# One matrix for queries and keys, and a new order of the work, in an attention and FP4 feed-forward layer

## The chip, the cores and the metric

The kernel runs on one core of one Trainium2 chip. The metric is the device time of one launch in microseconds (us). The kernel before takes 207.02 us (median of 3 runs, 206.89 to 207.2).

The engines of the core each work through their own list of instructions in order: TensorE (matrix products and transposes into PSUM), VectorE, ScalarE (functions of one input with a scale and a bias per partition), GpSimd, and SyncE, which here issues transfers. They wait for each other by semaphores.

## The reference, cut to what matters

One layer over x of 2048 rows by 128 columns, all fp32.

```python
x = x + attn(layernorm(x))
x = x + ffn(layernorm(x))

# attn
q = x @ Wq.T + bq ; k = x @ Wk.T + bk ; v = x @ Wv.T + bv
qk = q @ k.T                                           # 2048 x 2048
theta = 0.5 + 0.2*sigmoid(qk) + 0.15*tanh(qk) + 0.1*relu(qk)
out = softmax(theta) @ v
return out @ Wo.T + bo

# ffn: every operand is rounded to FP4 by blocks of 16
gate = fp4(x) @ fp4(w_gate).T ; y = fp4(x) @ fp4(w_up).T    # 352 columns
return fp4(silu(gate) * y) @ fp4(w_down).T
```

The inputs have biases that are not zero. The layer norms have no scale and no bias of their own.

## The kernel before, in words

**Tiles.** The 2048 rows are 16 row tiles of 128 (`NT`), numbered i. x is loaded in four pieces of four tiles. For the first norm the tiles go in pairs q = 0 to 7: two tiles have their statistics taken on VectorE (`statistics`), GpSimd raises the variances to the power -0.5 (`inverse_deviations`), then either VectorE normalizes the pair (`normalize` at L747) or, for the pairs in `NORM_ACT = (5, 7)`, ScalarE does (L436), after VectorE has worked out the product of mean and reciprocal deviation (`shift`).

**Queries, keys, values.** TensorE transposes the normalized tiles (`row_transposes`), ScalarE copies each group of four tiles to `xnT` (`evacuate_rows`). `projection(kind, g, b)` makes the keys or the queries of group g, 128 x 512, by an fp32 product that the hardware runs as two matmuls. ScalarE adds the bias and rounds to fp16 (`evacuate_projection`, L447), VectorE takes the rest that the rounding left (`remainder`, L754). The scores need three fp16 products (high by high, low by high, high by low). Wv and Wo are multiplied into one matrix (`value_weights`); the values' bias is sent through Wo by a product of its own (`value_bias`) and added to bo (`output_bias`), and GpSimd adds that to the residual rows (`residual_row`).

**One row tile of attention.** The scores of tile i come in two halves of 1024 keys, `scores_half(i, h)`, each in two banks of PSUM. ScalarE makes `half_score_tanh`, `score_tanh` and `rectify` (L473, L476, L479), 128 x 1024 each. VectorE makes `tanh_sum` (L822), `theta`, which adds the relu and takes the running maximum (L835), and `below_maximum` (L842). TensorE transposes the result in quarters (`transposes`, L1351), ScalarE takes the exponential (L485), TensorE multiplies by the values (`values`, L1363). The scores of a half may overwrite their banks once `theta` of the tile before has read them.

**The rest of a tile.** VectorE divides, adds the residual, takes the statistics of the second norm; GpSimd raises to the power -0.5 (`inverse_deviation`, L331); VectorE normalizes (`normalize2`, L876). Quantizing goes step by step (`STEPS`): in one step stand the normalized row i and the hidden row i - 2. It uses block maxima, scales and reciprocals on VectorE (L899, L907, L913), the division on GpSimd (L336), the magnitudes on ScalarE (L508), the rounding on VectorE (L918, L924), the multiplication on GpSimd (L344). TensorE transposes (`ffn_transposes`), ScalarE copies, TensorE makes `gate`, `up` and later `down`. The last steps, 16 and 18, are partly done on VectorE alone.

**Order.** No planner runs in the kernel: the order of each engine's calls is written out by hand, one list for each engine, with a loop over the steady tiles (`for j in range(6, 10)`). `idle_products` are products into an unused bank that keep TensorE busy where it would wait.

**Loads.** SyncE issues four pieces of x, three biases, bo, and the feed-forward weights. ScalarE issues Wk, Wq, Wo and Wv ahead of its first work.

## Time and profile before

| | |
|---|---|
| median of three runs | 207.02 us |
| profiled execution, its own time | 207.02 us |
| its span, from first to last instruction | 205.0 us |
| TensorE busy (matmul) | 196.7 us, 96%, 1370 instructions |
| VectorE busy | 188.8 us, 92%, 436 instructions |
| ScalarE busy | 162.7 us, 79%, 244 instructions |
| GpSimd busy | 68.6 us, 33%, 89 instructions |
| mean granted TensorE clock | 0.999 of 2.4 GHz |

Busy time is the time in which at least one instruction of an engine is under way; instructions of one engine overlap a little, so the sum of durations is above it. Outside the span lie 2.0 us of the execution's own time.

### The profile page before, as it was taken

Reading aid. Unit: us, or ns where it says so; the run is one execution under the profiler, and the core shown is the slowest. Engines: PE = TensorE matmul, PEld = TensorE weight load, DVE = VectorE, ACT = ScalarE, POOL = GpSimd, SP = SyncE. Lnnn points to the kernel's source line nnn. Section 1 sums busy time; section 2 is a strip of 40 time slices with the busy share of each in tenths; the row PEclk is TensorE's granted clock in tenths of the full one; section 3 lists DMA queues with packets and bytes.
Section 4 is the critical chain, followed back from the end, with each engine's and each line's share of the span. In section 5 each row is a group of like instructions: output and inputs, shape, how many; then the busy total and the mean of one; then the engine's idle time right before and its main releaser. Section 6 shows DMA issues by size and latency. Waiting matters only on the chain.

```text
span 205.0 us, 4039 instructions
## 1 busy us (share of the span) xinstructions
PE 196.7 (96%) x1370; PEld 159.1 (78%) x1370; DVE 188.8 (92%) x436; ACT 162.7 (79%) x244; POOL 68.6 (33%) x89
## 2 busy tenths in 40 slices
PE   7899989999999999999999999999999999999794
PEld 7845668687888887787878888878787879897683
DVE  0999999999999999999999999999999999989781
ACT  2179999999999998989898998889997898543220
POOL 1553555014273405050414112513231543244310
PEclk9999999999999999999999999999999999999999
DMA  5700000000000000000000000000000000000000
GB/s 144 220 11 2 3 0 0 5 0 0 3 0 0 2 3 0 0 17 1 14 0 16 2 0 16 13 0 16 0 13 3 3 0 16 0 13 26 23 18 26
DMA packets 4921, 3.21 MB, mean 16 GB/s; under 512 B 870, under 2 KB 4390, under 8 KB 4902
## 3 DMA queue, kind: packets, MB, share of 16 engines
q1 hardware_dynamic: 4326, 2.71, 4.6%
q10 hardware_dynamic: 576, 0.26, 0.5%
q8 instruction: 11, 0.18, 0.4%
q14 instruction: 8, 0.07, 0.1%
HBM read 1.92 MB, written 1.05 MB: 14 GB/s over the span
## 4 chain that ended last, share of the span: by engine, by line
PE 76%; DVE 14%; issue 3%; ACT 3%; DMA 2%; POOL 1%; DVEq 0%; ACTq 0%; POOLq 0%
PE ps L1363 25%; PE ps L1344 19%; PE ps L1351 13%; PE ps L1392 5%; PE ps L1374 4%; PE ps L1382 3%; PE ps L1402 3%; DMA x_sb<-in_L_attn_x_dram 2%; PE ps L1287 2%; DVE xn L747 1%; DVE ub L835 1%; DVE stats L729 1%; DVE qsc L899 1%; PE ps L1308 1%; ACT ps L479 1%
## 5 line engine op out<-in xcount | busy, mean ns | idle before, releaser
L1363 PE MATMUL ps<-vo,probT 128*128 128x129 f32 x512 | 67.7, 275 | 0.0
L1363 PEld LDWEIGHTS ps<-vo,probT 128*128 128x128 f32 x512 | 63.5, 192 | 4.0 <-issue 0.7
L485 ACT ACTIVATE probT<-ps 128x512 f32<-128x512 f32 x64 | 38.1, 609 | 7.8 <-PE ps L1351 7.3
L822 DVE SCALAR_TENSOR_TENSOR th<-th 128x1024 f32<-128x1024 f32 x32 | 39.0, 1217 | 0.1
L1351 PE MATMUL ps<-ident,ub 128*128 128x128 f32 x256 | 36.8, 273 | 0.3 <-ACT probT L485 0.3
L473 ACT ACTIVATE th<-ps 128x1024 f32<-128x1024 f32 x32 | 33.1, 1036 | 2.1 <-PE ps L1344 2.0
L336 POOL TENSOR_TENSOR qv<-qsrc,qsc 128x480 f32<-128x480 f32 (+2 forms) x17 | 16.4, 965 | 54.9 <-DVE qsc L913 54.9
L1351 PEld LDWEIGHTS ps<-ident,ub 128*128 128x128 f32 x256 | 30.0, 141 | 4.9 <-issue 0.5
L479 ACT ACTIVATE ps<-ps 128x1024 f32<-128x1024 f32 x32 | 33.6, 1050 | 0.0
L476 ACT ACTIVATE th<-ps 128x1024 f32<-128x1024 f32 x32 | 33.3, 1042 | 0.0
L331 POOL TENSOR_TENSOR rs<-ve,minus_half 128x1 f32<-128x1 f32 x16 | 14.0, 877 | 31.1 <-DVE ve L869 31.1
L344 POOL TENSOR_TENSOR qdst<-qv,qsc 128x480 f32<-128x480 f32 (+2 forms) x17 | 16.4, 967 | 22.7 <-DVE qv L924 22.7
L835 DVE CUSTOM_DVE_ANT_0 ub<-ps,th,rmax 128x1024 f32<-128x1024 f32 x16 | 20.4, 1278 | 0.2
L835 DVE CUSTOM_DVE_ANT_0 ub<-ps,th 128x1024 f32<-128x1024 f32 x16 | 19.4, 1213 | 0.4 <-ACT ps L479 0.2
L1344 PE MATMUL ps<-kT_hi,qT_hi 128*128 128x512 f16 x64 | 19.1, 379 | 0.7 <-DVE rmax L835 0.7
L842 DVE TENSOR_SCALAR ub<-ub,rmax 128x2048 f32<-128x2048 f32 x15 | 19.2, 1280 | 0.1
L1344 PE MATMUL ps<-kT_hi,qT_lo 128*128 128x512 f16 x64 | 19.0, 379 | 0.0
L1344 PE MATMUL ps<-kT_lo,qT_hi 128*128 128x512 f16 x64 | 19.0, 379 | 0.0
L1411 PE MATMUL ps<-ident 128*128 128x128 f32 x104 | 15.4, 309 | 1.5 <-POOL ident L287 1.5
L1411 PEld LDWEIGHTS ps<-ident 128*128 128x128 f32 x104 | 14.8, 224 | 1.9 <-POOL ident L287 1.5
L518 ACT COPY ffT<-ps 128x512 f32<-128x512 f32 (+2 forms) x19 | 10.1, 534 | 7.5 <-PE ps L1402 7.5
L508 ACT ACTIVATE qm<-qv 128x480 f32<-128x480 f32 (+2 forms) x19 | 10.3, 541 | 6.4 <-POOL qv L336 3.4
(96 smaller groups left out, 290.5 us busy)
## 6 DMA issues: line engine op xcount, KB each, us to landing
x_sb<-in_L_attn_x_dram SPq DMA_DIRECT2D x4, 256.0 KB, 4.9
out_dram<-xbo SPq DMA_DIRECT2D x16, 64.0 KB, 1.7
wgu_in<-in_L_ffn_w_gate_dram SPq DMA_DIRECT2D x1, 176.0 KB
wgu_in<-in_L_ffn_w_up_dram SPq DMA_DIRECT2D x1, 176.0 KB
wd_in<-in_L_ffn_w_down_dram SPq DMA_DIRECT2D x1, 176.0 KB, 5.8
w_in<-in_L_attn_Wk_dram ACTq DMA_DIRECT2D x1, 64.0 KB, 3.9
w_in<-in_L_attn_Wq_dram ACTq DMA_DIRECT2D x1, 64.0 KB, 4.7
w_in<-in_L_attn_Wo_dram ACTq DMA_DIRECT2D x1, 64.0 KB, 5.0
```

What stands on the lines that cost most here:

```text
L336: nc.gpsimd.tensor_tensor(blocks(qv[:, n % 2, c]), blocks(qsrc[:, n % 2, c]), over(scales_of(n)[:, 2, :]), ALU.mult).then_inc(s_v, 1)
L473: nc.scalar.activation(th1[:, i % 2, half(h)], scores[h], ACT.Tanh, scale=0.5)
L476: nc.scalar.activation(th2[:, i % 2, half(h)], scores[h], ACT.Tanh).then_inc(s_tanh[h], 1)
L479: nc.scalar.activation(scores[h], scores[h], ACT.Relu).then_inc(s_relu[h], 1)
L485: nc.scalar.activation(probT[:, i % 2, bank_cols(g)], ps[:, b, :], ACT.Exp, scale=0.1).then_inc(s_exp[g], 1)
L822: nc.vector.scalar_tensor_tensor(out=t, in0=th2[:, i % 2, half(h)], scalar=1.5, in1=t, op0=ALU.mult, op1=ALU.add).then_inc(s_sum[h], 1)
L835: nc.vector.tensor_tensor_reduce(out=ub[:, i % 2, half(h)], in0=scores[h], in1=th1[:, i % 2, half(h)], scale=1.0, scalar=start, op0=ALU.ad ...
L842: nc.vector.tensor_scalar(t, t, rmax[:, i % 2, 1:2], None, ALU.subtract).then_inc(s_below, 1)
L1344: ins = nc.tensor.matmul(scores[h][:, c], q[:, cols], k[:, kc], start=first, stop=last)
L1351: ins = nc.tensor.transpose(ps[:, b, (t % 4) * P:(t % 4 + 1) * P], ub[:, i % 2, t * P:(t + 1) * P], ident[:, :])
L1363: ins = nc.tensor.matmul(ps_pv, probT[:, i % 2, t * P:(t + 1) * P], vo[:, t, 0:VC], start=t == 0, stop=t == NT - 1)
L1411: nc.tensor.matmul(ps[:, b, 0:P], ident[:, :], ident[:, :], start=True, stop=True)
```

## The change

What it does:

- Wq and Wk are multiplied into one matrix. With mean-centred weights `wc = (sum of a weight row and its bias) / 128 - w`, the rows minus one, `xn - 1`, give `wc (xn - 1) = -(w xn + bias)`, since a normalized row sums to zero. So `(xn - 1)` itself serves as query, and `wcq` times `wck` times `(xn - 1)` as key, biases included. The projections of the queries, their evacuations and VectorE's remainders of them go. GpSimd rounds the rows to fp16 (`query_rows`) and takes the rest (`query_remainders`).
- The same for Wv, with Wo negated in its evacuation: `value_bias`, `value_bias_columns` and `output_bias` go, and `residual_row` waits for bo and x alone.
- ScalarE makes the centred weights: `weight_means`, `centred_weights`, three each. It subtracts one in `evacuate_rows`.
- The second norm moves to ScalarE; GpSimd makes minus mean times reciprocal deviation in two instructions (`minus_mean`).
- `NORM_ACT` is (1, 3, 4, 5, 6, 7).
- SyncE loads x pieces 0 and 1, Wv, bv, bo and the feed-forward weights. ScalarE issues Wk, bk, Wq, bq, Wo, then x pieces 2 and 3.
- The order of every engine's list is another one.

The diff, its core:

```diff
-    NORM_ACT = (5, 7)
+    NORM_ACT = (1, 3, 4, 5, 6, 7)
...
-            for c in range(4):
+            for c in range(2):
                 sp.dma_start(x_sb[:, 4 * c:4 * c + 4, :], x_rows[:, 4 * c:4 * c + 4, :]).then_inc(s_xin[c], 16)
-            for n, b in enumerate((bk, bq, bv)):
-                sp.dma_start(bias_col[:, n:n + 1], b.rearrange("(p a) -> p a", a=1)).then_inc(s_bias, 16)
+            sp.dma_start(w_in[:, 2, 0:D], Wv).then_inc(s_w["v"], 16)
+            sp.dma_start(w_in[:, 2, D:D + 1], bv.rearrange("(p a) -> p a", a=1)).then_inc(s_w["v"], 16)
...
             def residual_row(i):
-                pool.wait_ge(s_bo2, 1)
+                pool.wait_ge(s_bo, 16)
+                pool.wait_ge(s_xin[i // 4], 16)
                 nc.gpsimd.tensor_tensor(xbo[:, i, :], x_sb[:, i, :], bo_rows[:, :], ALU.add).then_inc(s_xbo, 1)
+
+            def query_rows(g):
+                pool.wait_ge(s_out["x"], g + 1)
+                nc.gpsimd.tensor_copy(qT_hi[:, bank_cols(g)], xnT[:, bank_cols(g)]).then_inc(s_qhi, 1)
+
+            def query_remainders(g):
+                pool.wait_ge(s_qhi, g + 1)
+                nc.gpsimd.tensor_tensor(qT_lo[:, bank_cols(g)], xnT[:, bank_cols(g)], qT_hi[:, bank_cols(g)],
+                                        ALU.subtract).then_inc(s_rest["q"], 1)
...
+            def minus_mean(i):
+                pool.wait_ge(s_rs, i + 1)
+                nc.gpsimd.tensor_tensor(shift2[:, 0:1], mv2[:, 0:1], rs2[:, :], ALU.mult).then_inc(s_shift, 1)
+                pool.wait_ge(s_shift, 2 * i + 1)
+                nc.gpsimd.tensor_tensor(shift2[:, 1:2], zero_col[:, :], shift2[:, 0:1],
+                                        ALU.subtract).then_inc(s_shift, 1)
...
-            for n, w in enumerate((Wk, Wq, Wo, Wv)):
-                act.dma_start(w_in[:, n, :], w).then_inc(s_w, 16)
+            for a, (kind, w, bias) in enumerate((("k", Wk, bk), ("q", Wq, bq))):
+                act.dma_start(w_in[:, a, 0:D], w).then_inc(s_w[kind], 16)
+                act.dma_start(w_in[:, a, D:D + 1], bias.rearrange("(p a) -> p a", a=1)).then_inc(s_w[kind], 16)
+            act.dma_start(w_in[:, 3, 0:D], Wo).then_inc(s_w["o"], 16)
+            for c in range(2, 4):
+                act.dma_start(x_sb[:, 4 * c:4 * c + 4, :], x_rows[:, 4 * c:4 * c + 4, :]).then_inc(s_xin[c], 16)
...
+            def weight_means(kind):
+                act.wait_ge(s_w[kind], 32)
+                a = ("k", "q", "v").index(kind)
+                nc.scalar.activation(w_scaled[:, a, 0:D + 1], w_in[:, a, 0:D + 1], ACT.Identity, scale=1.0 / D,
+                                     accum_out=w_mean[:, a:a + 1]).then_inc(s_wmean[kind], 1)
+
+            def centred_weights(kind):
+                act.wait_ge(s_wmean[kind], 1)
+                a = ("k", "q", "v").index(kind)
+                nc.scalar.activation(wc[:, a, :], w_in[:, a, 0:D], ACT.Identity, bias=w_mean[:, a:a + 1],
+                                     scale=-1.0).then_inc(s_wc[kind], 1)
...
+            def normalize2(i):
+                n = step_of_rows(i)
+                act.wait_ge(s_shift, 2 * i + 2)
+                wait(act, *scaled(last_rows(n)))
+                nc.scalar.activation(qsrc[:, n % 2, 0:D], xbo[:, i, :], ACT.Identity, bias=shift2[:, 1:2],
+                                     scale=rs2[:, :]).then_inc(s_nm, 1)
...
+            def weight_product(b):
+                claim(b, s_out["qk"], 1)
+                pe.wait_ge(s_wc["k"], 1)
+                pe.wait_ge(s_wc["q"], 1)
+                nc.tensor.matmul(ps[:, b, 0:D], wc[:, 0, :], wc[:, 1, :], start=True, stop=True).then_inc(s_mm["qk"], 1)
```

The new lists, where the prediction speaks of them. ScalarE, from its first work to the relu of (0, 1):

```python
weight_means("k"); centred_weights("k"); weight_means("q"); evacuate_weights(7); centred_weights("q")
weight_means("v"); normalize(0, 1); centred_weights("v"); evacuate_product(5); evacuate_rows(0, 4)
normalize(1, 1); normalize(2, 0); evacuate_rows(1, 6); evacuate_projection(0, 7); normalize(2, 1)
evacuate_wvo(6); evacuate_projection(1, 1); normalize(3, 0); normalize(3, 1); evacuate_rows(2, 2)
evacuate_values(0, 6); half_score_tanh(0, 0); evacuate_rows(3, 3); evacuate_projection(2, 4)
score_tanh(0, 0); evacuate_projection(3, 5); rectify(0, 0); evacuate_values(1, 7)
gate_up_magnitudes(); half_score_tanh(0, 1); score_tanh(0, 1); rectify(0, 1)
```

VectorE at the start, and GpSimd after the reciprocal deviations:

```python
statistics(0, 0); statistics(0, 1); statistics(1, 0); normalize(0, 0); shift(0, 1); statistics(1, 1)
statistics(2, 0); normalize(1, 0); shift(1, 1); statistics(2, 1); shift(2, 0); statistics(3, 0)
shift(2, 1); statistics(3, 1); gate_up_maxima(); shift(3, 0); shift(3, 1); remainder(0, 7); remainder(1, 1)
# GpSimd
query_rows(0); query_remainders(0); query_rows(1); query_remainders(1); divide_down()
residual_row(1); residual_row(2); divide_gate_up(0); divide_gate_up(1)
```

The loop of ScalarE and that of GpSimd over the steady tiles:

```python
for j in range(6, 10):
    score_tanh(j, 0); magnitudes(j - 4); rectify(j, 0); exponential(j - 1, 0, 4); half_score_tanh(j, 1)
    score_tanh(j, 1); exponential(j - 1, 2, 4); rectify(j, 1); normalize2(j - 3); evacuate_ffn(j - 4, 4)
    exponential(j - 1, 1, 5); half_score_tanh(j + 1, 0); half_tanh(j - 4); exponential(j - 1, 3, 5)
for j in range(6, 10):
    fp4_rows(j - 4); minus_mean(j - 3); scaled_rows(j - 3); inverse_deviation(j - 2)
```

TensorE's loop now runs `values(j - 3, ...)`, `up(j - 6)` and `gate(j - 5)` beside `scores_half(j, ...)`; before it ran `values(j - 2, ...)`, `gate(j - 4)` and `up(j - 4)` beside `scores_half(j, 1)` and `scores_half(j + 1, 0)`.

## Rows read from the trace of the kernel before

**Rows 1.** Busy time by stage: us, then each engine with its instructions, clock, DMA
```profile
20.00:25.00 5.00, 5.00 (x30) 3.10 (x30) 4.81 (x9) 4.82 (x6) 3.14 (x4) 1.00 0.02 3
...
40.00:50.00 10.00, 10.00 (x68) 7.39 (x67) 9.91 (x24) 10.00 (x16) 1.99 (x5) 1.00 0.00 1
...
90.00:100.00 10.00, 10.00 (x74) 8.19 (x73) 9.85 (x21) 8.92 (x14) 2.94 (x3) 1.00 0.03 8
...
180.00:190.00 10.00, 9.67 (x67) 8.08 (x65) 9.06 (x27) 3.85 (x8) 4.31 (x5) 1.00 0.07 20
```

**Rows 2.** Chain that ended last: start in us, us, engine and line
```profile
27.18 1.19 DVE ub L835
...
28.44 1.47 PE ps L1344 x6
...
47.13 0.86 PE ps L1287 x2
```

**Rows 3.** Instructions by form: busy us, mean ns of one, idle before and releaser
```profile
L1287 PE MATMUL ps<-xnT,wT 128*128 128x512 f32 x16 | 8.3, 599 | 0.0
...
L876 DVE TENSOR_SCALAR qsrc<-xbo,mv,rs 128x128 f32<-128x128 f32 x16 | 5.6, 352 | 1.1 <-POOL rs L331 1.1
...
L754 DVE SCALAR_TENSOR_TENSOR qT_lo<-ps,bias_col,qT_hi 128x512 f16<-128x512 f32 x4 | 3.0, 745 | 0.0
...
L307 POOL TENSOR_TENSOR wgu_q<-wgu_in,wgu_s 88x512 f32<-88x512 f32 x2 | 2.1, 1057 | 3.9 <-DVE wgu_s L782 3.9
...
L436 ACT ACTIVATE xn<-x_sb,nmr,rstd 128x128 f32<-128x128 f32 x4 | 1.8, 486 | 0.2 <-DVE nmr L740 0.2
...
L452 ACT COPY wvoT<-ps 128x128 f32<-128x128 f32 x1 | 0.2, 243 | 0.0
```

**Rows 4.** Timeline of TensorE, first scores: start us, us, instructions
```profile
16.80 0.59 PE L1344 MATMUL ps<-kT_hi,qT_hi 128*128 128x512 f16 x2
```

**Rows 5.** Timeline of ScalarE in the first rows
```profile
18.29 1.02 ACT L473 ACTIVATE th<-ps 128x1024 f32<-128x1024 f32 x1 [0.43 <-PE ps L1344]
...
21.46 1.02 ACT L479 ACTIVATE ps<-ps 128x1024 f32<-128x1024 f32 x1
...
25.16 0.68 ACT L447 ACTIVATE qT_hi<-ps,bias_col 128x512 f16<-128x512 f32 x1
25.73 1.02 ACT L479 ACTIVATE ps<-ps 128x1024 f32<-128x1024 f32 x1
26.67 1.02 ACT L473 ACTIVATE th<-ps 128x1024 f32<-128x1024 f32 x1
...
54.10 1.06 ACT L479 ACTIVATE ps<-ps 128x1024 f32<-128x1024 f32 x1
```

**Rows 6.** Timeline of VectorE at the start
```profile
4.72 0.49 DVE L729 BATCH_NORM_STATS2 stats<-x_sb 128x6 f32<-128x128 f32 x2 [4.72 <-DMA x_sb<-in_L_attn_x_dram]
...
5.53 0.48 DVE L729 BATCH_NORM_STATS2 stats<-x_sb 128x6 f32<-128x128 f32 x2
...
13.93 0.17 DVE L734 TENSOR_SCALAR mv<-mv 128x2 f32<-128x2 f32 x1
...
16.57 1.20 DVE L770 TENSOR_REDUCE wgu_s<-wgu_in 88x64 f32<-88x1024 f32 x1
```

**Rows 7.** What reads and writes x: count, shortest/median/longest ns, first and last start
```profile
L302 POOL TENSOR_TENSOR xbo<-x_sb,bo_rows x16: 451/456/1432, 20.9 to 66.8; 128x128 f32<-128x128 f32 x16
...
L270 SPq DMA_DIRECT2D x_sb<-in_L_attn_x_dram x4: 382/426/432, 0.7 to 2.1; - x4
...
DMA to landing us min/median/max: 4.0/4.9/5.6
```

**Rows 8.** The line of the second norm's reciprocal deviation, same columns
```profile
L331 POOL TENSOR_TENSOR rs<-ve,minus_half x16: 548/892/1461, 42.6 to 186.4; 128x1 f32<-128x1 f32 x16
```

**Rows 9.** Timeline of VectorE near the end
```profile
187.46 0.34 DVE L876 TENSOR_SCALAR qsrc<-xbo,mv,rs 128x128 f32<-128x128 f32 x1
...
188.12 0.23 DVE L899 TENSOR_REDUCE qsc<-qsrc 128x8 f32<-128x128 f32 x1
```

More of the change, by code:

```diff
@@ L1462, in _ @@
             values(1, 2)
-            projection("q", 3, 7)
+            transposes(2, 2, 4)
             values(1, 3)
@@ L1510, in _ @@
+                up(j - 6)
+                values(j - 3, 1)
+                transposes(j - 2, 2, 4)
+                values(j - 3, 2)
+                scores_half(j, 0)
+                ffn_transposes(j - 5, 4)
+                transposes(j - 2, 1, 5)
+                values(j - 3, 3)
+                gate(j - 5)
+                transposes(j - 2, 3, 5)
                 if j >= 7:
                     down(j - 7)
-                transposes(j - 1, 2, 4)
+                scores_half(j, 1)
+                transposes(j - 1, 0, 4)
@@ L1514, in _ @@
+            values(7, 0)
+            up(4)
+            values(7, 1)
+            transposes(8, 2, 4)
+            values(7, 2)
+            scores_half(10, 0)
+            ffn_transposes(5, 4)
+            transposes(8, 1, 5)
+            values(7, 3)
+            gate(5)
+            transposes(8, 3, 5)
+            scores_half(10, 1)
             values(8, 0)
-            transposes(8, 3, 5)
+            up(5)
+            transposes(9, 0, 4)
             down(3)
             values(8, 1)
+            scores_half(11, 0)
@@ L1554, in _ @@
+            values(10, 3)
             transposes(11, 1, 5)
-            transposes(11, 2, 4)
+            ffn_transposes(8, 4)
+            scores_half(13, 1)
+            gate(8)
             values(11, 0)
@@ L1605, in _ @@
             up(12)
+            transposes(15, 2, 2)
             transposes(15, 1, 1)
             values(15, 0)
-            transposes(15, 2, 2)
+            down(9)
             values(15, 1)
```

869 lines of the change are left out of this document (421 added, 448 removed).

## The prediction

> **What bounds the kernel now.** I read the busy time by stage first, then the chain of waits, then each engine's timeline around the first rows, last the end. The reader is to see in the stage table [rows 1] that TensorE is busy 10.00 of every 10 us from 40 us on and through the middle, that VectorE (9.91, later 9.85) is never far behind it, and that ScalarE is at 10.00 in 40 to 50 us but only 8.92 in 90 to 100 us: the first rows are tight on three engines, the steady rows on TensorE with VectorE just behind. Between 180 and 190 us TensorE drops to 9.67 and ScalarE to 3.85: there the last row's chain runs, one step at a time. So a microsecond of TensorE work taken out after about 28 us shortens the span, if the other two keep up; ahead of that, what counts is when the first scores, and the first tanh, start. The chain says the same [rows 2]: at 27.18 us VectorE's sum and maximum of the first row's second half (1.19 us) lets go the scores of 28.44 us, and from there the chain stays almost wholly on TensorE; the query projection at 47.13 us stands in it with 0.86 us.
>
> **Part by part. TensorE.** Four of the eight projections go. By form they are sixteen half matmuls of 599 ns each [rows 3], two to a projection, and one projection holds the engine 0.86 us [rows 2]. Query projection 0 and 1, the bias product of the values and the seven idle products lie ahead of 28.44 us, in a stretch set by others; projections 2 and 3 lie in the saturated stretch: 2 x 0.86 = 1.72 us gained there. The one product Wq by Wk that is added (128 x 128, two quarter-size matmuls) is done before the first rows arrive in the transposes, cost nothing; uncovered it would be about 0.2 us.
>
> **The start.** The first scores stand at 16.80 us, the tanh of their first half at 18.29, its relu at 21.46 [rows 4, 5]. In the new order VectorE keeps two of the eight pairs of the first norm and does all statistics first. A pair of norms costs it 2 x 0.25 = 0.5 us in its timeline (342 ns each, overlapping), so its last statistics, now ending 13.93 + 0.17 = 14.1 us [rows 6], end 6 pairs x 0.5 = 3.0 us earlier, less about 0.5 of small shifts and waits for the last x pieces, and then it has the 1.20 us reduction of the gate weights [rows 6] ahead of the last shifts: the last shift comes at about 13.8 us. ScalarE does six pairs instead of two; two of its norms take 2 x 0.39 = 0.8 us (486 ns each, the next starting about 0.1 us before the end) [rows 3]. Counting its queue from the shift of pair 3 on (evacuation of rows 0.5, pair 0.8, pair 0.8, rows 0.5, keys 0.58, pair 0.8, wvo 0.24, keys 0.58, pair 0.8, pair 0.8, rows 0.5, values 0.5) from 9.8 us gives 9.8 + 7.4 = 17.2 us for the first tanh, 1.1 us sooner than 18.29. The six new passes over the weights cost about 0.24 us each (the 128 x 128 copy [rows 3]), 1.4 us, between about 6 and 9 us; what hides them is that ScalarE waits there for transposes anyway; uncovered they would be in the path in full, but then only as far as the rows are late. Between the first tanh and its relu the queue holds 0.9 + 0.5 + 0.58 + 0.9 + 0.58 = 3.5 us, against 3.17 now: relu at 20.7, 0.8 us sooner. The relu of the second half (25.73 now, with a query evacuation at 25.16, 0.57 us, in the queue ahead of it [rows 5]) has the first relu 0.94 (the pitch from 25.73 to 26.67 [rows 5]), values 0.48, gate weights 0.94 and two tanh of 0.91 ahead of it, 4.2 us: 24.9, and the second tanh of that half is ready at 24.9 as well; the VectorE sum then takes 1.15, the maximum 1.2: the scores that now wait until 28.44 start at 27.3. That is 1.1 us.
>
> **The transfers.** x pieces 2 and 3 go behind five issues on ScalarE's queue. Four issues begin between 0.7 and 2.1 us [rows 7], one each 0.47, so piece 2 is issued near 0.7 + 5 x 0.47 = 3.1 us instead of 1.7 and lands, at the median 4.9 and at most 5.6 us of the trace [rows 7], between 8.0 and 8.7 us. VectorE begins at 4.72 us and has a pair of statistics each 0.81 us [rows 6], so it wants that piece at 4.7 + 4 x 0.81 + 0.6 = 8.5 us. Nothing to 0.2 us is lost; a landing late by 1 us would cost the start up to 1 us. The weights' biases are small transfers behind these and are wanted by 7 us only for passes that have cover.
>
> **Queries on GpSimd.** The fp16 part and its rest are two passes of 128 x 512 for each of four groups. No row has that; the nearest is the 88 x 512 multiply of 1057 ns [rows 3]. From below, an even pass would be as the 128 x 128 add at its quickest, 451 ns [rows 7]; from above, the same add once took 1432 ns, so 1057 + 980 = 2.0 us. I take 1.06. The last reciprocal deviation ends about 13.3, so the first queries are ready at 13.3 + 2.1 = 15.4 us, ahead of the keys' remainder at about 15.3 to 15.5: no loss against 16.80. Then gate and down weights queue: 2.1 + 0.8 + 0.9 + 2.1 = 5.9, to 21.3 us, and ScalarE's magnitudes ask for them at 22.1.
> The 128 x 128 add that takes 451 ns at its quickest and 1432 ns at its slowest shows that the same GpSimd instruction can be held up by 0.98 us [rows 7]. By the Trainium skill (GPSIMD Engine Reference, Key points), GpSimd shares its SBUF interfaces with VectorE and contends with VectorE instructions that have two SBUF inputs; the tanh sum is such an instruction, so the trace's spread agrees, and the rule speaks against moving work to GpSimd. By that rule the conversions before the first tanh sum would go undisturbed, while the small products of the second norm would each be stretched when they meet a tanh sum.
>
> **VectorE and ScalarE in the rows.** VectorE loses the second norm, 352 ns [rows 3] with about 0.26 us of the engine, and four query remainders of 745 ns [rows 3], 0.66 us of the engine. ScalarE loses four query evacuations (0.58) and gets sixteen norms of about 0.44. In steady rows ScalarE goes from 8.92 per 10 us, 9.1 per row of 10.2 us, to 9.5: 0.7 us of slack a row, so hidden. In rows 0 to 4 there is none. From the relu of (0,0) to that of (4,0), at 54.10 us [rows 5], its queue loses 3 x 0.58 of queries, 0.37 of small quantizing work moved behind, and 0.34 of waits, and gains values 0.48, one exponential 0.48 and one norm 0.40: net 1.1 us less, so ScalarE is 0.8 + 1.1 = 1.9 us ahead at (4,0), and TensorE by itself 1.1 + 1.72 = 2.8. The new order also asks the scores of row 5 about 1.3 us of TensorE work earlier (gate, up go behind them). There are some 1.8 us now between the maximum of (4,0) and those scores, and 0.3 us between relu and maximum: 0.8 us of it is left over, so ScalarE allows 2.7. I take 2.7 as what the saturated stretch gains.
>
> **The wait that is added.** ScalarE waits for a reciprocal (548 ns at its quickest, 1461 at its slowest [rows 8]), then two tiny GpSimd products. No row has them: from below nothing, since the reciprocal before them may end under a tanh sum in any case; from above two times the quickest reciprocal, 1.1 us. I take 0.7, nearer to the reciprocal, the one row of a single column on that engine. Behind that norm on ScalarE stand the feed-forward evacuation and an exponential, for which TensorE waits. In the loop the norm is put after the second relu, some 3.7 us after the relu that starts the maximum next to its variance, and the chain needs 0.9 + 1.0 + 0.7 = 2.6: covered. At the end it isn't: the last row's norm now starts at 187.46 and the reduction behind it at 188.12 [rows 9]. The reciprocal ends about 0.5 us ahead of that norm; with 0.7 more on GpSimd and 0.44 on ScalarE in place of 0.34 the reduction starts at 188.2 to 188.4: 0.1 to 0.3 us late, and the same for row 14. The idle products that are moved fill gaps. I take 0.3 us lost.
>
> **Sum.** 2.7 - 0.3 = 2.4 us. The profiled execution has a span of 205.0 us in 207.02 us, equal to the median 207.02: 207.0 - 2.4 = 204.6 us.
>
> **Rivals.**
> A, ScalarE sets more of the start: its queue begins late (bias columns or x piece 2 about 1 us late) and the 0.8 us of leftover are not there. Speaks for it: 10.00 busy at 40 to 50 us. Then only 2.4 - 1.3 = 1.1 is gained: 205.9. Chance 0.16.
> B, more is gained: the start goes by VectorE, whose work up to row 3 falls by 3 us, and the end loses nothing: 1.3 + 1.72 + 1.0 = 4.0, 203.0. Against: ScalarE's queue as counted. Chance 0.14.
> C, the other side: the new wait in ScalarE's queue becomes the bound of the rows. The chain variance, reciprocal, products, norm is late by w a row, because tanh sums hold up two or three of the small GpSimd instructions by up to 0.98 us each [rows 7, 8]. ScalarE then needs 9.5 + w of 10.2: it decides from w = 0.7, eats the whole gain at 0.7 + 2.4/12 = 0.9 over 12 rows, and at w = 1.0 gives 204.6 + 12 x 0.3 = 208.2. Against it: 1.1 us of cover in the loop. Chance 0.13.
> D, the change of queries does not come off: conversions on GpSimd take 2.0 us each, the first scores come at 17.4 instead of 15.5, the weights at 25.1 instead of 21.3, so ScalarE's magnitudes stand 3 us: 207.6. For it: the spread in [rows 7]; against: no tanh sum runs at 13 to 18 us. Chance 0.09.
> My forecast, 204.6, has 0.48, with 203.6 to 205.7 of its own.
>
> **Numbers.** A change under 0.2% (0.4 us) cannot be told from none here. Faster: the forecast, B, nearly all of A: 0.76. Within 0.2%: the low ends of C and D and the rest of A: 0.08. Slower: C, D: 0.16. Range 202.9 to 207.5.
>
> **What would show it.** The first scores near 15.5 and the first tanh near 17.2 us; the scores of the second half of row 1 near 27.3; TensorE at 10.00 from there, four projections of 0.86 in place of eight; ScalarE 9.3 to 9.5 per 10 us in the middle, with no wait at the second norm; the last reduction 0.1 to 0.3 us later against its variance. Wrong would be: idle TensorE in the middle, ScalarE waiting for GpSimd, conversions of 2 us, or statistics waiting for x.

## The result, and the profile after

The changed kernel takes 211.71 us (median of four executions, 209.79 to 212.03), the kernel before beside it 206.95 us (206.85 to 207.20): the ratio is 1.02, with a 95% interval of 1.0133 to 1.0266. Slower by about 2%, where 1.2% faster was forecast. The profiled execution took 209.79 us, with a span of 207.7 us. Two more executions gave 209.50 and 212.03 us. Medians below are over all executions of a kernel; ratios leave out those at a lower clock that lie more than 1.5% above the fastest, so the two can differ.

The stages, by the same view as [rows 1] (us of the stretch, then TensorE, its weight loads, VectorE, ScalarE and GpSimd, then TensorE's granted clock, the DMA share and GB/s):

```profile
5.00:10.00 5.00, 3.23 (x25) 2.85 (x24) 3.54 (x23) 2.12 (x9) 2.82 (x4) 1.00 0.80 176
10.00:15.00 5.00, 3.14 (x10) 1.72 (x11) 3.39 (x22) 4.16 (x12) 1.65 (x3) 0.73 0.28 74
15.00:20.00 5.00, 4.18 (x22) 2.49 (x21) 4.30 (x10) 4.13 (x11) 4.74 (x7) 0.93 0.00 2
20.00:25.00 5.00, 4.16 (x21) 2.31 (x18) 2.95 (x9) 5.00 (x9) 3.72 (x6) 1.00 0.01 2
...
40.00:50.00 10.00, 9.93 (x75) 7.74 (x73) 9.76 (x16) 9.87 (x15) 2.56 (x5) 1.00 0.01 2
...
90.00:100.00 10.00, 10.00 (x74) 8.28 (x73) 9.82 (x21) 9.60 (x16) 3.95 (x6) 1.00 0.03 9
```

The middle is as forecast: TensorE at 10.00, ScalarE at 9.60. What is new lies in front. In the two stretches between 5 and 15 us VectorE is busy only 3.54 and 3.39 of 5 us, and from 10 to 15 us TensorE's granted clock is 0.73, which is an average over its two levels, 2.4 and 1.2 GHz. VectorE's timeline, beside [rows 6] (start, us; in brackets the idle time before and what ended it):

```profile
4.77 0.49 DVE L828 BATCH_NORM_STATS2 stats<-x_sb 128x6 f32<-128x128 f32 x2 [4.77 <-DMA x_sb<-in_L_attn_x_dram]
...
11.51 0.48 DVE L828 BATCH_NORM_STATS2 stats<-x_sb 128x6 f32<-128x128 f32 x2 [2.83 <-DMA x_sb<-in_L_attn_x_dram]
...
25.15 1.67 DVE L907 SCALAR_TENSOR_TENSOR th<-th 128x1024 f32<-128x1024 f32 x1
```

VectorE has used up the first two pieces of x at 8.7 us and waits 2.83 us for the third. The transfers, by operation (KB each, median us from issue to landing), beside the 4.9 us of [rows 7]:

```profile
x_sb<-in_L_attn_x_dram SPq DMA_DIRECT2D x2, 256.0 KB, 4.2
x_sb<-in_L_attn_x_dram ACTq DMA_DIRECT2D x2, 256.0 KB, 8.6
...
w_in<-in_L_attn_Wo_dram ACTq DMA_DIRECT2D x1, 64.0 KB, 6.6
```

TensorE's timeline, beside [rows 4], shows the rest: it waits 1.39 us for Wo, its first key projection (two matmuls) takes 1.91 us at the lower clock, the next one 1.02, and the first scores stand at 19.42 us in place of 16.80.

```profile
9.28 0.33 PE L1337 MATMUL ps<-ident,w_in 128*128 128x128 f32 x1 [1.39 <-DMA w_in<-in_L_attn_Wo_dram]
...
13.46 1.91 PE L1350 MATMUL ps<-xnT,qkT 128*128 128x512 f32 x2
...
16.90 1.02 PE L1350 MATMUL ps<-xnT,qkT 128*128 128x512 f32 x2
...
19.42 0.59 PE L1401 MATMUL ps<-kT_hi,qT_hi 128*128 128x512 f16 x2
```

ScalarE's timeline, beside [rows 5]: the first tanh at 21.03 in place of 18.29 us, its relu at 24.39 in place of 21.46.

```profile
21.03 1.03 ACT L544 ACTIVATE th<-ps 128x1024 f32<-128x1024 f32 x1
...
24.39 1.03 ACT L550 ACTIVATE ps<-ps 128x1024 f32<-128x1024 f32 x1
```

One sum tells where the loss is. From the first scores to the last result the kernel before takes 202.92 - 16.80 = 186.1 us, the changed one 205.59 - 19.42 = 186.2 us. So the whole loss of 2.6 to 2.8 us between these two executions stands ahead of the first scores, and the part behind them, which by the forecast should have gained (TensorE's two query projections alone are 1.72 us), gained nothing. The experiments are about these two halves.

### The profile page after: what moved, and what is told of

Read it like the earlier page. It is cut to its first block, busy times and chain, and to the rows that moved or that the text cites. A ratio compares the mean times of both kernels' runs of the same rounds, so it can differ in the third digit from the quotient of the medians.

```text
span 207.7 us, 4045 instructions
## 1 busy us (share of the span) xinstructions
PE 192.8 (93%) x1340; PEld 155.2 (75%) x1340; DVE 183.0 (88%) x410; ACT 171.5 (83%) x274; POOL 83.4 (40%) x131
## 4 chain that ended last, share of the span: by engine, by line
PE 57%; DVE 7%; POOL 3%; issue 3%; ACT 1%; POOLq 0%; ACTq 0%; DVEq 0%
PE ps L1420 20%; PE ps L1401 14%; PE ps L1408 9%; PE ps L1449 4%; PE ps L1431 3%; PE ps L1439 3%; PE ps L1459 3%; DVE qv L1003 1%; DVE th L907 1%; POOL qdst L375 1%; DVE qv L997 1%; POOL rs L354 1%; DVE ga L960 1%; DVE ub L920 1%; ACT probT L556 1%
## 5 line engine op out<-in xcount | busy, mean ns | idle before, releaser
L907 DVE SCALAR_TENSOR_TENSOR th<-th 128x1024 f32<-128x1024 f32 x32 | 39.5, 1233 | 1.5 <-ACT th L547 1.5
L1408 PE MATMUL ps<-ident,ub 128*128 128x128 f32 x256 | 37.7, 273 | 1.0 <-ACT probT L556 1.0
L367 POOL TENSOR_TENSOR qv<-qsrc,qsc 128x480 f32<-128x480 f32 (+2 forms) x17 | 17.2, 1012 | 31.9 <-DVE qsc L992 31.9
L375 POOL TENSOR_TENSOR qdst<-qv,qsc 128x480 f32<-128x480 f32 (+2 forms) x17 | 17.4, 1021 | 23.3 <-DVE qv L1003 23.3
L354 POOL TENSOR_TENSOR rs<-ve,minus_half 128x1 f32<-128x1 f32 x16 | 10.1, 630 | 33.2 <-DVE ve L956 33.2
L1449 PE MATMUL ps<-wdT,ffT 128*128 128x128 f32 (+1 forms) x96 | 13.5, 276 | 0.3 <-ACT ffT L597 0.2
L1468 PE MATMUL ps<-ident 128*128 128x128 f32 x84 | 12.3, 307 | 1.5 <-POOL ident L297 1.5
L1431 PE MATMUL ps<-wguT,ffT 128*128 128x352 f32 x32 | 12.6, 476 | 1.0 <-ACT ffT L597 0.9
```

The source lines that it names most:

```text
L375: nc.gpsimd.tensor_tensor(blocks(qdst[:, n % 2, c]), blocks(qv[:, n % 2, c]), over(scales_of(n)[:, 1, :]), ALU.mult).then_inc(s_xhq, 1)
L907: nc.vector.scalar_tensor_tensor(out=t, in0=th2[:, i % 2, half(h)], scalar=1.5, in1=t, op0=ALU.mult, op1=ALU.add).then_inc(s_sum[h], 1)
L1408: ins = nc.tensor.transpose(ps[:, b, (t % 4) * P:(t % 4 + 1) * P], ub[:, i % 2, t * P:(t + 1) * P], ident[:, :])
L1449: ins = nc.tensor.matmul(ps_dn, ffT[0:m, n % 2, D + t * P:D + (t + 1) * P], wdT[0:m, t, :], start=t == 0, stop=t == 2)
```

## The experiments

The theory after reading the trace: (1) the feed-forward weights, now issued at 3.06 us beside x, make x pieces 2 and 3 and Wo late; (2) TensorE, waiting for them, loses its clock; (3) something else, in VectorE or ScalarE, bounds the first rows. The rivals: the move of the loads as such is harmless and the slow part is the new start, or the new wait of ScalarE. In what follows "full clock" is an execution whose mean granted clock is 0.998 or more; in the others it is 0.975 to 0.992. The chip changes between some of the experiments. The kernel before ran at full clock in every execution beside the experiments, from 206.76 to 207.43 us.

| kernel (executions) | at full clock | clock lower |
|---|---|---|
| changed kernel (6) | 1: 209.50 | 5: 209.79 to 212.03 |
| loads back (10) | 5: 207.12 to 208.92 | 5: 209.96 to 210.93 |
| feed-forward weights wait, three chips (21) | 15: 206.51 to 208.84 | 6: 209.84 to 211.09 |
| same, GpSimd gated, two chips (20) | 18: 206.24 to 207.16 | 2: 208.75, 209.66 |
| same, and six idle products (11) | 11: 206.24 to 207.10 | none |
| weights wait, 27 idle products (10) | 10: 206.94 to 209.65 | none |
| same, GpSimd gated (11) | 11: 206.57 to 207.98 | none |
| changed kernel, GpSimd gated (5) | 1: 207.95 | 4: 209.07 to 212.08 |

**The loads, from both sides.** One kernel is the changed one with the four pieces of x first on SyncE's queue, as before, and the weights on ScalarE's:

```diff
-            for c in range(2):
+            for c in range(4):
                 sp.dma_start(x_sb[:, 4 * c:4 * c + 4, :], x_rows[:, 4 * c:4 * c + 4, :]).then_inc(s_xin[c], 16)
-            sp.dma_start(w_in[:, 2, 0:D], Wv).then_inc(s_w["v"], 16)
...
-            for c in range(2, 4):
-                act.dma_start(x_sb[:, 4 * c:4 * c + 4, :], x_rows[:, 4 * c:4 * c + 4, :]).then_inc(s_xin[c], 16)
+            act.dma_start(w_in[:, 2, 0:D], Wv).then_inc(s_w["v"], 16)
```

> The changed kernel with the order of its loads put back: all four x pieces on SyncE's queue first, Wk, bk, Wq, bq, Wo, Wv on ScalarE's, then bv, bo and the feed-forward weights on SyncE's. Theory T (the late x pieces are the whole loss): VectorE no longer waits 2.83 us for the third piece, the first scores come at 15.5 to 16.5 instead of 19.42, the scores of (1,1) near 28.0 instead of 31.64, TensorE's clock stays up in 10 to 15 us, and the time is 204.5 to 206.5. Rival R1 (ScalarE sets the rows now, and the end waits at the second norm): the start comes earlier but the time stays at 207.5 or above, slower than before.

Measured: 209.44 us (207.12 to 210.93), ratio 1.0072 (1.003 to 1.0115). No wait for x but the first; first scores at 17.03 us in a profile of 207.54 us. The start came near to what I expected, the time did not: even at full clock no execution is below 207.12 us, so the late x pieces are not the whole loss, and in half of the executions the clock is low although x is in time. The other is the kernel before with x pieces 2 and 3 behind the four weights on ScalarE's queue:

> The kernel before with only the new places of x pieces 2 and 3: on ScalarE's queue behind Wk, Wq, Wo and Wv. Theory T: the third piece lands near 11.0 to 11.5 us where VectorE asks for it at 9.7 us, so VectorE waits 1.5 to 2 us and the time is 208.3 to 209.2. Rival R1, the loads matter little by themselves: within 0.4 us of before, 206.6 to 207.4.

Measured: 206.86 us, ratio 0.9995 (0.9985 to 1.0004), no wait for x: my expectation missed. There x pieces 2 and 3 are issued from 2.62 us on, the feed-forward weights from 3.53; the pieces land 6.3 us after their issue, still before VectorE, which is slower to get there, wants them. So moving x pieces to the other queue costs nothing by itself.

**The feed-forward weights, made to wait.** One line in the changed kernel:

```diff
+            sp.wait_ge(s_xin[2], 16)
             for a, w in enumerate((w_gate, w_up)):
                 sp.dma_start(wgu_in[:, WT * a:WT * a + WT, :],
```

> The changed kernel with one wait more on SyncE: the feed-forward weights are issued only when x piece 2 has landed. Tells why the piece is late. Theory S (shared transfer time): the 0.53 MB of feed-forward weights, issued at 3.06 us beside piece 2, slow it; without them it lands near 8 us instead of 11.5 and VectorE's statistics do not wait for x. Rival Q (place on the queue alone): it lands at 10.5 or later all the same.

> The kernel of the look with the waiting feed-forward weights (206.51 us), run again in rounds. Its profiled execution has first scores at 16.20 us, 0.6 sooner than before, and ends 0.6 sooner. Theory T (the late x pieces explain the loss, and the clock at the start the spread): runs at full clock 206.4 to 206.6, others 1 to 3 us above them, median 206.5 to 209. Rival: the wait also steadies the clock and all runs lie within 0.5 us of 206.5.

Measured: 206.51 us in the first execution; then, in ten more, 208.32 us (206.93 to 210.91), ratio 1.0035 (1.0002 to 1.0068). At full clock these ten reach up to 208.38, above the 206.6 I had set. What waits for x, in the trace of the first execution (the view of one tile):

```profile
L481 ACTq DMA_DIRECT2D x_sb<-in_L_attn_x_dram x2: 452/452/453, 3.1 to 3.6; - x2
its engine sat idle before it (us, times) until:
  DMA x_sb<-in_L_attn_x_dram: 4.8, 1
```

The two pieces are issued at 3.1 and 3.6 us as in the changed kernel, land 5.4 us later instead of 8.6 (5.7 and 5.9 in two other traces of kernels with this wait), and VectorE waits once, at the start. The weights' bytes beside x were the cause. The first scores stand at 16.20 us. By the Trainium skill (DMA: Bandwidth & Descriptors, Issuing engines are not separate DMA queues), issuing on several engines saves the issue time alone, since the transfers run on the same DMA engines; the 8.6 against 5.4 us agree.

**The clock.** The same kernel spread over 4 us. A first try filled the changed kernel's start with 14 idle products:

> The changed kernel with fourteen idle products more in TensorE's gaps at the start: six ahead of Wo's transpose, three ahead of the product of the weights, five after the second transposes of rows. Theory C (the clock): the granted clock of 0.73 in 10 to 15 us comes from TensorE standing idle; with the gaps filled it stays at 1.00, the first key projection takes 0.86 us instead of 1.9, and the runs near 211.7 come down to 209.5 or less. Rival: the clock is a result and costs nothing on the path: the median stays within 0.4 us of 211.7 or the fill delays transposes and the time rises.

Measured: 210.35 us (209.43 to 210.40), ratio 1.0153 (1.0131 to 1.0176); the clock still fell in three of four executions, so with x late these products were not enough, and VectorE still waited 2.92 us for x. Next, 27 idle products in TensorE's gaps from 8 to 31 us with the weights waiting:

```diff
+            idle_products(4, 3)
             weight_transposes(7)
+            idle_products(3, 3)
             weight_product(5)
...
+            idle_products(3, 3)
             projection(0, 7)
```

> The same with 27 idle products more in TensorE's gaps between 8 and 31 us (4, 3, 3, 3, 2, 2, 6 and 4). Theory C: the spread of the new kernels comes from TensorE's clock falling after its gaps; with them filled all runs lie within 0.5 us of each other, at 206.3 to 207.2. Rival: the spread stays, some runs 2 us or more above the quickest.

Measured: 208.63 us (206.94 to 209.65), ratio 1.0078 (1.0044 to 1.0112). No execution lost the clock, but the spread of 0.5 us that I expected did not come; there are two groups at full clock: five at 206.94 to 207.77, five at 209.50 to 209.65. So the clock is one thing and there is another of 2 us. In the stage table, 10 to 20 us, of the kernel without fills in an execution of 210 us and more:

```profile
10.00:15.00 5.00, 3.28 (x12) 1.57 (x11) 4.63 (x23) 4.21 (x11) 3.95 (x7) 0.72 0.43 108
15.00:20.00 5.00, 5.00 (x20) 3.46 (x20) 2.90 (x9) 3.62 (x9) 2.85 (x4) 0.60 0.00 0
```

and with the fills:

```profile
10.00:15.00 5.00, 4.60 (x28) 3.26 (x28) 4.72 (x24) 4.91 (x13) 3.89 (x7) 1.00 0.45 110
15.00:20.00 5.00, 4.96 (x30) 3.22 (x28) 3.81 (x9) 4.96 (x11) 3.65 (x5) 1.00 0.00 0
```

TensorE's busy 5.00 at a clock of 0.60 is the same work taking longer, not more work.

**Which engine holds the first rows?** Three of the four evacuations of the values went from ScalarE to VectorE:

> The waiting kernel with three of the four evacuations of values (0.48 us each) taken from ScalarE and given to VectorE, where it waits 1.09 us for a tanh. Theory A (ScalarE bounds the first rows, and so the 1.72 us taken from TensorE turns into idle time there): the relu of row 4, first half, comes 0.8 to 1.4 us sooner than 53.25, and the time at full clock falls by as much, to 205.1 to 205.8. Rival V (VectorE's chain of tanh sum and maximum bounds them): the time stays within 0.3 us of 206.5 or rises.

Measured: 208.14 us (207.78 to 208.53), ratio 1.0053 (1.0034 to 1.0073), and from the first scores to the last result 204.10 - 16.94 = 187.2 us, 1.1 more. Less work on ScalarE and more on VectorE is worse, as the rival V had it. Then the second norm went back to VectorE, as `tensor_scalar` right ahead of the block maxima, without `minus_mean`:

> The waiting kernel with the second norm back on VectorE, right before each block maximum, and without the two small GpSimd products. Theory N (the second norm on ScalarE costs at the end, 0.3 us by my prediction): the time falls by 0.2 to 0.6 us. Rival S (it relieves VectorE and is worth having): the time rises by 0.5 us or more, since VectorE loses 0.26 us a row in rows where it is at 9.7 of 10 us.

Measured: 211.27 us (210.65 to 211.91), ratio 1.0204 (1.0171 to 1.0238). It is much slower, so the new norm on ScalarE isn't the fault. Its trace also showed a candidate for the other 2 us. VectorE's first tanh sum, and GpSimd's timeline beside it:

```profile
22.04 3.91 DVE L882 SCALAR_TENSOR_TENSOR th<-th 128x1024 f32<-128x1024 f32 x1
```

```profile
21.48 0.61 POOL L321 CAST qT_hi<-xnT 128x512 f16<-128x512 f32 x1
22.05 0.45 POOL L316 TENSOR_TENSOR xbo<-x_sb,bo_rows 128x128 f32<-128x128 f32 x1
22.47 1.16 POOL L325 TENSOR_TENSOR qT_lo<-xnT,qT_hi 128x512 f16<-128x512 f32 x1
23.58 1.28 POOL L316 TENSOR_TENSOR xbo<-x_sb,bo_rows 128x128 f32<-128x128 f32 x3
```

The sum, 1.22 us elsewhere, takes 3.91 us and ends at 25.95, which is 1.1 us after GpSimd's last add at 24.86. It begins 0.01 us ahead of GpSimd's add of 22.05. In the 206.51 us execution it begins 0.08 us ahead of that add:

```profile
21.93 1.22 DVE L908 SCALAR_TENSOR_TENSOR th<-th 128x1024 f32<-128x1024 f32 x1
```

```profile
22.01 1.45 POOL L316 TENSOR_TENSOR xbo<-x_sb,bo_rows 128x128 f32<-128x128 f32 x1
```

There the add takes 1.45 us and the sum its 1.22. So less than a tenth of a microsecond decides which of the two is held, and when it is the sum, it can be held until GpSimd's unbroken run of instructions is over. In the changed kernel's profile it is between the two: the sum begins with a conversion, takes 1.67 us (above), and the add behind that conversion takes 1.43. From the first scores to the last result the kernel with the norm back on VectorE takes 207.99 - 16.30 = 191.7 us, 5.6 above 186.1. The hold is 1.5 of them: VectorE's second sum begins 27.26 - 16.30 = 11.0 us after the first scores, in the 206.51 us execution 25.62 - 16.20 = 9.4 (VectorE had stood idle for 1.1 us ahead of it there, which takes up the rest of the 2.7). The other 4.1 come in the rows behind, with the second norm on VectorE. In two profiles of the waiting kernel, both with the clock low before 20 us, the sum took 2.95 and 3.09 us, and from the first scores to the last result it was 186.7 and 186.8: a hold of 1.7 and 1.9 us cost 0.6 and 0.7 there. In the values' experiment the first tanh sum took 1.30 us, so I put its 1.1 us down to VectorE's added work.

**GpSimd gated.** Two waits keep GpSimd off until VectorE's first sums are done; each stands ahead of work that nobody wants soon:

```diff
+            pool.wait_ge(s_sum[0], 1)
             query_rows(2)
             residual_row(3)
             query_remainders(2)
+            pool.wait_ge(s_sum[1], 1)
             residual_row(4)
```

With the 27 idle products, and without them:

> The changed kernel with the feed-forward weights behind the third x piece, 27 idle products in TensorE's gaps from 8 to 31 us, and two more waits on GpSimd: the third group's query rounding waits for VectorE's first tanh sum (first half), and the residual add of row 4 for that of the second half. H (GpSimd's unbroken run of conversions and adds holds VectorE's first tanh sum back, and this makes the second level at full clock): the first tanh sum takes 1.2 to 1.3 us, all runs lie at 206.3 to 207.4 us and none at 208.2 to 209.7. Rival (the level at 209.5 at full clock comes from something else, such as the fills): the runs still fall into two groups near 207.3 and 209.6. A third way: GpSimd, held back by the waits, brings weights or queries late, and all runs lie 0.5 to 1 us higher than 206.9.

> The same without the 27 idle products. H together with the clock: runs with the clock granted in full (0.998 and above) lie at 206.3 to 207.2 us, runs with a clock of 0.984 to 0.992 near 209 to 210, and none between at full clock. If the fills are worth nothing, it has the same distribution as the kernel with them.

Measured: 207.32 us (206.57 to 207.98) with and 206.62 us (206.24 to 206.96) without the products, all at full clock; ratios 1.0011 (1.0 to 1.0022) and 0.9985 (0.9976 to 0.9994). The group at 209.5 is gone; 207.98 is above the 207.4 I had set. The 27 products cost 0.7 us; in the profile with them the first ones end at 9.7 us and push Wo's transpose from 8.0 to 9.6. This was another chip, so ungated and gated ran once more on one chip, with a third kernel, the changed one with the gates alone:

> The changed kernel with the feed-forward weights behind the third x piece, nothing else, on the same chip as the next one. H (GpSimd's unbroken run holds VectorE's first tanh sum, and the clock falls in some executions, on any chip): 206.5 to 211, with at least a third of the runs above 208. Rival C (the spread belonged to the chip): all runs at 206.2 to 207.2, like the kernel with GpSimd's two waits.

> The same with GpSimd's two waits for VectorE's first tanh sums. H: 206.2 to 207.0 with the clock in full; where the clock is 0.984 to 0.992, 208.5 to 209.5. Rival C: the same distribution as the kernel without the waits, whatever it is on this chip. Against the kernel before: 0.1 to 0.25% faster.

> The changed kernel with GpSimd's two waits alone, the feed-forward weights still issued beside x. H: the first tanh sum takes 1.2 to 1.3 us, but the first scores still stand at 18.5 to 19.5 us, 2.3 to 3 us later than with the loads put right, and the time is 209 to 210 us. Rival (the late x pieces cost little, the loss was GpSimd's): 207 to 208.

Measured: ungated 207.43 us (206.63 to 211.09), ratio 1.0023 (1.0001 to 1.0046), eight executions at full clock up to 208.84; four of all ten are above 208, as expected. Gated 207.08 us (206.45 to 209.66), ratio 1.0005 (0.9983 to 1.0026): at full clock never above 207.16, the two others at a clock of 0.982. The changed kernel with the gates alone: 211.17 us (207.95 to 212.08), ratio 1.0073 (1.0045 to 1.0101); its clock fell in four of five, and its first scores stand at 18.89 us. Its median is above the 209 to 210 expected. Over all kernels in which the weights wait, with the work divided as in the change and the reference's whole work done, 9 of 25 executions at full clock are above 208 us without the gates, and none of 40 with them. No execution of the group at 209.5 was profiled, though: that the held sum is what made it is inferred from its going with the gates, and the largest price of a hold that a trace shows is 1.5 us. VectorE's first sum and GpSimd's conversion behind the gate, in the gated kernel:

```profile
22.25 1.22 DVE L910 SCALAR_TENSOR_TENSOR th<-th 128x1024 f32<-128x1024 f32 x1
```

```profile
23.53 0.61 POOL L321 CAST qT_hi<-xnT 128x512 f16<-128x512 f32 x1 [1.22 <-DVE th L910]
```

**Less work in the first rows.** Where did the TensorE work go that was taken out? Both engines beside it carry the feed-forward weights' quantizing in rows 0 to 3. It was cut to 16 columns: VectorE's rounding, ScalarE's magnitudes (each with gates and 27 products), then both (gates alone). These three kernels leave out most of the weights' rounding.

> The kernel with both waits and the fills, in which VectorE rounds only 16 columns of the feed-forward weights (the rounding of the rest is left out): about 3.3 us of VectorE's work less in rows 0 to 3. V (VectorE bounds the first rows, and this is where the 1.7 us taken from TensorE went): from the first scores to the last result it takes 185.1 us or less in place of 186.1, and the time is 205.3 to 206.0. Rival S (ScalarE bounds them): still 186.1 and 206.5 to 207.

> The kernel with both waits and the fills, in which ScalarE makes the magnitudes of 16 columns of the feed-forward weights alone, and VectorE's rounding, of unchanged length, reads the loaded weights in their place (so the weights' rounding is not the reference's): about 1.2 us of ScalarE's work less in rows 0 to 2. V (VectorE bounds): from the first scores to the last result within 0.3 us of the 186.1 before, time 206.4 to 207. S (ScalarE bounds): 185.3 or less, time 205.4 to 206.

> The kernel with both repairs, in which the rounding and the magnitudes of the feed-forward weights are done on 16 columns only (most of the weights' rounding is left out): about 3.3 us of VectorE's work and 1.2 of ScalarE's less in rows 0 to 3. If the two bound the first rows in turn: TensorE has no wait over 0.3 us between 25 and 60 us, and from the first scores to the last result it takes 184.9 us or less. If a third thing bounds them (the chain of the first row, the exponentials at rows 4 and 5): 185.3 to 186.1, with idle TensorE near 55 to 60 us.

Measured, from the first scores to the last result: 202.37 - 16.83 = 185.5 us with less VectorE, 202.71 - 16.61 = 186.1 with less ScalarE, 201.96 - 16.62 = 185.3 with both (times 206.78, 207.34 and 206.42 us; the last ratio 0.9989, 0.9953 to 1.0025; six executions at full clock, 205.51 to 206.47). The gated kernel takes 202.61 - 16.52 = 186.1 there. So VectorE's 3.3 us are worth 0.5, ScalarE's 1.2 nothing, both 0.75. The quantizing is a part of what holds the first rows, not the whole. Why ScalarE's share is worth nothing stands in its trace: with the magnitudes cut it waits for the scores of (0,1) instead, and the tanh of 24.07 begins no sooner after the first scores than before.

```profile
24.07 1.02 ACT L547 ACTIVATE th<-ps 128x1024 f32<-128x1024 f32 x1 [0.84 <-PE ps L1404]
```

What stays is in TensorE's waits between 17 and 70 us (us in total, times, the longest), of the gated kernel,

```profile
PE ps L1404 <- DVE rmax L923: 1.5, 2, 1.4
PE ps L1411 <- ACT probT L559: 1.0, 1, 1.0
PE ps L1404 <- DVE kT_lo L854: 0.6, 1, 0.6
PE ps L1353 <- ACT xnT L490: 0.6, 1, 0.6
PE ps L1434 <- ACT ffT L600: 0.4, 1, 0.4
```

and of the kernel before:

```profile
PE ps L1344 <- DVE rmax L835: 0.7, 1, 0.7
PE ps L1308 <- DVE bo_rows L767: 0.5, 1, 0.5
```

The kernel with both reductions has the same first four waits within 0.1 us. They hang on the last rows and keys (the waits of 0.6 us for `xnT` and `kT_lo`) and on the chain of the first row (tanh, tanh, relu, sum, maximum, exponential). No run changed these, so this part is read from the waits and not shown by an experiment.

**The version that keeps the gain.** Both repairs and six idle products, two in each of TensorE's gaps at 8.6, 10.9 and 12.9 us:

```diff
+            idle_products(2, 3)
             weight_product(5)
...
+            idle_products(2, 3)
             projection(0, 7)
             row_transposes(1, 1, 6)
+            idle_products(2, 3)
             value_weights(6)
```

> Both repairs (feed-forward weights behind the third x piece, GpSimd's two waits) and six idle products, two in each of TensorE's gaps at 8.6, 10.9 and 12.9 us, 0.55 us each time, less than the gap. If the idle stretches bring the clock down: no run with a clock under 0.998, all at 206.3 to 207.2 us. If such short fills are not enough: a fifth of the runs or more at 208.5 to 210 us with a clock of 0.98 to 0.99, as without them. If the fills delay the path: all runs 0.3 us or more above 206.6.

Measured: 206.58 us (206.24 to 207.10, eleven executions, all at full clock), ratio 0.9981 (0.9972 to 0.9990). It is faster than the kernel before by 0.4 us, and level with the gates alone at their best (206.62). Over the kernels in which the weights wait, the two that moved work to VectorE left aside (the clock fell in one of their eight executions), the clock fell in 12 of 51 executions without products in the gaps, and in none of 52 with them.

## Why the prediction was wrong

**The transfers** are the step that failed first. It said that nothing to 0.2 us is lost, from a landing of 4.9 to 5.6 us [rows 7]. That row holds for x beside the traffic of the kernel before. In the new lists the feed-forward weights stand behind five issues on SyncE's queue in place of eight, at 3.06 us in place of 4.68, and x pieces 2 and 3 are issued at 3.10 us: 0.53 MB (3 x 176 KB) went beside them, and they landed after 8.6 us. The wait was 2.83 us. The prediction even named its price (a landing late by 1 us costs up to 1 us), and counted the issues ahead of x on its own queue, but not what the other queue would send meanwhile.

**The clock** was no step at all. The prediction let idle products and gaps in the start cost nothing. TensorE was busy 3.23 of 5 us between 5 and 10 us and 3.14 of the next 5, where its clock was 0.73 (the kernel before: 4.40 and 4.67 of 5, clock 1.00); most executions that lost it lie 2 us or more above the quickest of the same kernel. The forecast took every duration of the start from rows at full clock.

**Queries on GpSimd.** Sized well: rounding 0.61 and remainder 1.16 us, 1.77 a group where 2.1 was taken, and rival D's 2.0 for each is off. By-form rows of the changed kernel (mean ns of one, idle before):

```profile
L354 POOL TENSOR_TENSOR rs<-ve,minus_half 128x1 f32<-128x1 f32 x16 | 10.1, 630 | 33.2 <-DVE ve L956 33.2
L569 ACT ACTIVATE qsrc<-xbo,shift,rs 128x128 f32<-128x128 f32 x16 | 7.9, 497 | 2.1 <-POOL shift L361 2.0
L324 POOL TENSOR_TENSOR qT_lo<-xnT,qT_hi 128x512 f16<-128x512 f32 x4 | 4.6, 1159 | 0.2
L320 POOL CAST qT_hi<-xnT 128x512 f16<-128x512 f32 x4 | 2.4, 609 | 0.0
```

But the collision was looked for on the wrong side. The prediction read the spread of the 128 x 128 add, 451 to 1432 ns [rows 7], as GpSimd being held up, and said that tanh sums would stretch GpSimd's small products. The reciprocal ahead of those products takes 630 ns in the mean, less than its median of 892 in [rows 8]. And in the kernel with the second norm back on VectorE the third group's conversion belongs to a run of GpSimd without a gap, and VectorE's two-input sum was the one held: 3.91 us in place of 1.22. By the Trainium skill (GPSIMD Engine Reference, Key points), the two contend where a VectorE instruction has two SBUF inputs; the traces agree, and show that VectorE can be the loser.

**The start.** With loads and GpSimd put right it nearly came: first scores 16.52 us (forecast 15.5), first tanh 18.13 (17.2), relu 21.50 (20.7), scores (1,1) 28.65 (27.3). The queue of ScalarE was summed well: from the evacuation of the first rows to the first tanh it takes 18.13 - 10.75 = 7.4 us, the forecast's 7.4. It begins 0.95 us late, at 10.75 instead of 9.8:

```profile
8.60 0.28 ACT L514 ACTIVATE woT<-ps 128x128 f32<-128x128 f32 x1 [1.46 <-PE ps L1340]
...
10.75 0.69 ACT L490 ACTIVATE xnT<-ps,minus_one 128x512 f32<-128x512 f32 x1
```

ScalarE stands idle for 1.46 us until Wo is transposed, and three of the six passes over the weights come behind that, with a pair of norms and the weight product. The step that let these passes be hidden between 6 and 9 us failed for those three. So the start gains 0.3 at its first scores and nothing at the relu and at (1,1), where 1.1 was forecast. That is rival A's queue that begins late, though neither a bias column nor x made it so. There is a slip in the sum for VectorE too: its pairs of norms fall from six to two, so four pairs go, 2.0 us and not 3.0. Its last statistics end at 13.1 us, where the forecast makes them end at 11.6; ScalarE's last norms don't wait for them.

**The saturated stretch.** The step "1.72 us gained there", and 2.7 in all, failed too, and it is the one that stays wrong when the start is put right. TensorE was busy 59.03 us between 20 and 80 us before and 56.09 in the gated kernel, 2.9 less: the work went. From the first scores to the last result both take 186.1 us, so its idle time grew by as much, and 2.5 us of that lies between 20 and 35 us (the kernel before, then the gated one):

```profile
20.00:35.00 15.00, 14.29 (x98) 10.46 (x98) 14.59 (x22) 14.77 (x20) 8.22 (x9) 1.00 0.01 1
20.00:35.00 15.00, 11.79 (x69) 7.51 (x70) 12.34 (x15) 14.91 (x21) 6.91 (x10) 1.00 0.01 1
```

The prediction had TensorE saturated from 28.44 us on and let the other two engines keep up; with less to do TensorE comes to its waits sooner, and what it waits for comes no sooner. The last rows are now evacuated behind the first tanh (19.05 us) and not ahead of it (17.28), so scores (0,1) start at 22.48 us in place of 21.68 although the first scores are 0.3 us earlier. Scores (1,1) wait 1.4 us for the maximum of (0,1), where they waited 0.7, and the transposes behind them 1.0 us for an exponential. From the relu of (0,0) to that of (4,0) ScalarE gains 0.6 us and not 1.1: the latter comes at 53.52 us, 0.6 ahead of [rows 5], not 1.9. From 80 to 180 us TensorE is busy 100.00 of 100 us in both, so nothing is got back or lost behind that.

**The wait that is added** was right in size, wrong in its result. The two products take 0.5 us from the start of the first to the norm (190.09 to 190.59; 0.7 taken), ScalarE waits 2.0 us in all for the sixteen norms, and rival C did not happen: ScalarE's 9.60 in the middle never bound. At the end the last row goes from its variance to its reduction in

```profile
189.24 0.14 DVE L956 TENSOR_SCALAR ve<-mv 128x1 f32<-128x1 f32 x1
...
190.59 0.49 ACT L569 ACTIVATE qsrc<-xbo,shift,rs 128x128 f32<-128x128 f32 x1
...
191.11 0.28 DVE L978 TENSOR_REDUCE qsc<-qsrc 128x8 f32<-128x128 f32 x1 [0.16 <-ACT qsrc L569]
```

1.9 us, where the kernel before took 188.12 - 185.44 = 2.7: there the reciprocal began only at 186.35 us, behind a product of 1.01 us on GpSimd, and the norm 0.6 us after the reciprocal's end, behind VectorE's instructions. 0.3 us of loss was forecast, and the step itself is 0.8 us shorter.

**The loss in parts** is known only roughly. By the times, the lower clock is worth 211.7 - 209.5 = 2.2 us, the missing gates 209.50 - 207.95 = 1.55 (one execution each, on two chips, neither profiled), and the late transfers 207.95 less 206.6 to 207.1, 0.9 to 1.3. By the profiles, x late and the clock low together move the first scores from 16.52 us (gated kernel, 206.70 us) to 18.89 (changed kernel with gates, 209.07 us), and behind them both take 186.1. What is left, 206.6 to 207.1, where 204.6 was forecast, is the start that began late and the stretch that did not gain. The parts aren't independent: with x late, the clock fell nine times of eleven, with x in time and the weights waiting 12 times of 51. The loads put back, with x in time and the weights not waiting, lost it five times of ten, so late x is not the only thing that brings it. That TensorE's idle stretches bring the clock down is borne out by the fills. Why it falls in some executions of one kernel and not in others was not settled, nor which link of the first row's chain is worth how much.

## What to carry to other kernels

A landing time read from a trace holds only beside the traffic of that trace: when loads change places, list what every queue has in flight in that stretch, and let bulk that is wanted late wait for what is wanted first. Work taken from a busy engine is worth its time only where no chain through other engines stands beside it; look at who waits for whom where the first tiles pass, not at the busy share. Put GpSimd's loose work where VectorE has no long two-input instruction, by a wait if need be, and time a changed start over several executions, as one may hide two levels that are 2 us apart.

## What was not expected of the hardware

- A 1.22 us VectorE instruction took 3.91 us beside GpSimd instructions of 0.45 to 1.28 us that followed each other without a gap; in another execution, in which it began 0.08 us ahead of GpSimd's add and not 0.01, it took its 1.22 us and the add 1.45 us in place of 0.45.
- 256 KB of x landed in 8.6 us in place of 5.4 to 5.9 when 0.53 MB of other loads were issued on the other queue at the same time.
- Six idle products of 0.28 us, 1.7 us in all, kept the clock in eleven executions of eleven; they cost no time that could be told.
